# One-bank PSUM units, DMA transposes and row-wise masks in an attention and low-rank FFN layer

**Trace summary.** One profiled execution on the slowest core, in us unless ns is written; L12 is line 12 of the kernel. 1 busy time (PEld: TensorE's weight loads), 2 busy tenths in 40 slices (PEclk: granted clock), 3 DMA queues, 4 the chain that ended last, 5 costly groups with the idle time before them and its releaser, 6 DMA issues.

```text
span 915.1 us, 17546 instructions; the slowest of 8 cores (906.4 to 915.1 us)
## 1 busy us (share of the span) xinstructions
PE 828.3 (91%) x5728; PEld 314.2 (34%) x5728; DVE 557.2 (61%) x635; ACT 540.4 (59%) x762; POOL 142.6 (16%) x186
## 2 busy tenths in 40 slices
PE   3999999999999999999999989999988988888794
PEld 1444333433333333322323333222332323222483
DVE  2647555656676556766668775667776656751715
ACT  1332222466566656577767557778456787666676
POOL 4000000121001014310001530000540000320400
PEclk9999999999999999999999999999999999999997
DMA  8999550010000026001113301113201100503202
GB/s 132 168 173 116 58 91 3 2 25 1 2 1 1 2 50 182 1 1 47 47 47 140 91 2 47 47 66 139 74 1 47 48 1 1 186 1 100 85 2 93
DMA packets 9876, 53.05 MB, mean 58 GB/s; under 512 B 1216, under 2 KB 1216, under 8 KB 6720
## 3 DMA queue, kind: packets, MB, share of 16 engines
q0 software_dynamic: 2592, 17.83, 13.3%
q1 hardware_dynamic: 7200, 34.10, 11.3%
HBM read 61.36 MB, written 12.58 MB: 81 GB/s over the span
## 4 chain that ended last, share of the span: by engine, by line
PE 75%; DVE 8%; ACT 6%; issue 6%; DMA 4%; POOL 1%; DVEq 0%; SPq 0%; ACTq 0%; POOLq 0%
PE PU L552 13%; PE AVP L665 8%; PE PU L536 7%; PE PU L647 7%; PE PU L565 6%; PE AVP L670 5%; PE PU L720 5%; PE PU L651 5%; PE PU L733 4%; PE PU L683 3%; DMA xr<-xr 2%; ACT pt L1003 2%; PE PU L604 2%; PE PU L758 2%; DVE xr L926 2%
## 5 line engine op out<-in xcount | busy, mean ns | idle before, releaser
L1003 ACT ACTIVATE pt<-PU 128x1024 bf16<-128x1024 f32 (+1 forms) x320 | 282.0, 895 | 161.8 <-PE PU L651 152.4
L863 DVE TENSOR_REDUCE mxs<-PU 128x2 f32<-128x1024 f32 x192 | 234.5, 1225 | 146.5 <-PE PU L536 139.1
L1103 POOL TENSOR_SCALAR_AFFINE_SELECT pt<-pt 128x256 bf16<-128x256 bf16 x128 | 53.4, 419 | 590.6 <-ACT pt L1003 589.9
L552 PE MATMUL PU<-x_bf,wqk_bf 128*128 128x512 bf16 x512 | 121.0, 383 | 16.4 <-DMA wqk_bf<-wqk 15.1
L665 PE MATMUL AVP<-pt,v_all 128*64 128x512 bf16 (+3 forms) x640 | 118.8, 369 | 11.2 <-DVE q_all L898 5.0
L647 PE MATMUL PU<-q_all,k_all 64*128 64x512 bf16 (+3 forms) x640 | 115.2, 356 | 11.9 <-ACT pt L1003 4.5
L651 PE MATMUL PU<-negm,c 64*128 64x512 bf16 (+3 forms) x640 | 113.8, 349 | 0.0
L670 PE MATMUL AVP<-pt,ones 128*64 128x512 bf16 (+3 forms) x640 | 112.1, 351 | 0.0
L536 PE MATMUL PU<-k_all,q_all 64*128 64x512 bf16 (+3 forms) x576 | 97.6, 352 | 12.3 <-ACT pt L1003 4.8
L552 PEld LDWEIGHTS PU<-x_bf,wqk_bf 128*128 128x128 bf16 x512 | 46.3, 98 | 75.5 <-issue 26.1
L665 PEld LDWEIGHTS AVP<-pt,v_all 128*64 128x64 bf16 x640 | 36.1, 107 | 101.9 <-issue 94.7
(11 more groups left out here) (97 smaller groups left out, 885.7 us busy)
## 6 DMA issues: line engine op xcount, KB each, us to landing
w<-w SPq DMA_DIRECT2D x12, 1024.0 KB, 6.0
xr<-xr SPq DMA_DIRECT2D x16, 512.0 KB, 8.1
out<-xr SPq DMA_DIRECT2D x16, 512.0 KB, 2.7
x_bf<-xc POOLq DMA_DIRECT2D x4, 1024.0 KB, 41.1
wqk_bf<-wqk POOLq DMA_DIRECT2D x8, 512.0 KB, 25.0
w<-w POOLq DMA_DIRECT2D x1, 4096.0 KB, 97.8
k_all<-w SPq DMA_DIRECT2D x4, 1024.0 KB, 10.7
wv_bf<-wv POOLq DMA_DIRECT2D x2, 1024.0 KB, 46.4
```

Source lines behind the costliest of these rows:

```text
L552: mm = e.matmul(PU[:, lo:lo + 512], wqk_bf[:, o:o + 128], x_bf[:, 4096 * c + 512 * cc:4096 * c + 512 * cc + 512], start=(cc == 0), stop=(c ...
L863: e.reduce_max(partial(p)[:, :, ii, 2 + kc:3 + kc], both(s), axis=AX.X).then_inc(s_ud, 1)
L1003: e.activation(pt[n % NPT][:, :].rearrange("q (h w) -> q h w", h=2)[:, :, 0:w], both(s, w), AF.Exp).then_inc(s_ua, 1)
```

**Timings so far.**

| what | us |
|---|---|
| time, median of 3 runs (range) | 914.88 (914.71 to 917.95) |
| profiled execution, own time | 916.61 |
| its span on the slowest core, core 7 (all cores 906.4 to 915.1) | 915.1 |
| TensorE matmuls busy (share of the span) | 828.3 (91%) |
| VectorE busy | 557.2 (61%) |
| ScalarE busy | 540.4 (59%) |
| GpSimd busy | 142.6 (16%) |
| granted TensorE clock, mean of core 7 | 0.978 |

**Task.**

```
x   = layernorm(x + attention(x) @ w_proj.T)        # 16 heads of 64, causal
x   = layernorm(x + ffn(x))
ffn = (gelu(x @ U1 @ V1 + b1) @ U2) @ V2 + b2       # rank 256, 4096 hidden
# the softmax of attention:
e = exp(a - max(a));  p = e / (sum(e) + 1e-06);  p = p + 1e-08;  p = p / sum(p)
```

**Modification.**

- V (`v`), the projection, P (`u1`), Q (`q2`) and the last product are computed and emptied in units of one bank each, where they took a pair of banks. Chunks 0 to 2 now use the steps `pk` and `v3` that the last chunk had.
- The TensorE transposes `tr` of chunks 0 to 2, and ScalarE's copies behind them, are replaced by one DMA transpose per tile of 128 rows (`td`), issued by SyncE, straight into `q_all`.
- b2 was added by GpSimd. Now VectorE computes `x*rstd + b2` in one operation, and the `v3` step subtracts `mean*rstd` while it adds the product.
- The mask of a diagonal block (`md`) was written by two matmuls over 128 rows; now by four over 64 rows each, with swapped copies of the identity and the mask.
- Each tile's next input rows are loaded right after its own store, where they waited for the stores of all four.
- The cost model of `order()` has other figures, so the static order changes.

```
-BY_DVE = ("md", "mr", "ms", "mf", "nm", "vs", "pj", "u1", "q2", "v2", "pk", "u3", "v3")
-HALVED = ("v", "cv", "pj", "u1", "q2")
-ONE_BANK = ("qk", "nm", "vs", "h", "pk", "u3", "g", "v3")
+BY_DVE = ("md", "mr", "ms", "mf", "nm", "vs", "u1", "q2", "pk", "u3", "v3")
+HALVED = ("cv",)
+ONE_BANK = ("qk", "v", "nm", "vs", "h", "pk", "u1", "q2", "u3", "g", "v3")
...
-    if s[0] in ("st", "mf", "mr", "ms"):
+    if s[0] in ("md", "st", "mf", "mr", "ms"):
         return "rows"
...
-AHEAD, CAP = 250, 1000
-IDLE = {"ACT": 0.5, "DVE": 0.3, None: 0.0}
-WEIGHT = {"tail": 900, "value": 700, "score": 1000, "maximum": 800, "projection": 100}
+AHEAD, CAP = 2250, 6250
+IDLE = {"ACT": 0.1, "DVE": 0.1, None: 0.0}
+WEIGHT = {
+    "tail": (600, 600, 600, 600),
+    "value": (400, 400, 400, 400),
+    "score": (700, 700, 700, 700),
+    "maximum": (500, 500, 500, 500),
+    "projection": (0, 0, 0, 0),
+}
...
+            if s[1] < 4 * LAST:
+                place(("td", s[1]), "SP", end[s], 8000)
...
-                for h in range(2):
-                    lo = col(s, h)
-                    e.matmul(PU[:, lo:lo + 512].rearrange("q (a b) -> q a b", a=4), I_bf[:, :],
-                             M_TL[:, :].unsqueeze(1).broadcast_to([128, 4, 128]),
-                             start=True, stop=False, skip_group_check=True)
+                for one, mask in ((I_bf, M_TL), (I_sw, M_sw)):
+                    for h in range(2):
+                        r, lo = 64 * h, col(s, h)
+                        e.matmul(PU[:, lo:lo + 512].rearrange("q (a b) -> q a b", a=4),
+                                 one[r:r + 64, :],
+                                 mask[r:r + 64, :].unsqueeze(1).broadcast_to([64, 4, 128]),
+                                 start=(one is I_bf), stop=False, skip_group_check=True)
...
             elif kind == "u1":
                 _, c, rt = s
-                if rt == 0:
-                    free(s[:2])
-                    e.wait_ge(s_u1, 16)
-                    e.wait_ge(s_ua, emptied["tr", 4 * c + 3])
-                lo = col(s[:2], rt)
+                free(s)
+                e.wait_ge(s_u1, 16)
+                for t in range(4):
+                    e.wait_ge(s_td[t], 16 * (c + 1))
+                lo = col(s)
...
+                else:
+                    e.wait_ge(s_nb, n_nb[tt])
+                    e.scalar_tensor_tensor(row, PU[:, lo:lo + 512], mr[:, t:t + 1], row,
+                                           ALU.subtract, ALU.add).then_inc(s_ud, 1)
...
-            elif kind == "u1" and s[2] == 1:
-                e.tensor_copy(P_bf[:, :].rearrange("q (h w) -> q h w", h=2),
-                              both(name)).then_inc(s_ud, 1)
...
+            elif kind == "u1":
+                lo, a = col(s), 512 * s[2]
+                e.tensor_copy(P_bf[:, a:a + 512], PU[:, lo:lo + 512]).then_inc(s_ud, 1)
...
-                e.tensor_scalar(xr[t][:, :], xr[t][:, :], mv[:, 2 * t:2 * t + 1], rst[:, t:t + 1],
-                                ALU.subtract, ALU.mult).then_inc(s_nb, 1)
+                if tt == 0:
+                    e.wait_ge(s_b2, 16)
+                e.wait_ge(s_n1, tt + 1)
+                e.tensor_tensor(mr[:, t:t + 1], mv[:, 2 * t:2 * t + 1], rst[:, t:t + 1],
+                                ALU.mult).then_inc(s_mr, 1)
+                e.scalar_tensor_tensor(xr[t][:, :], xr[t][:, :], rst[:, t:t + 1], b2b[:, :],
+                                       ALU.mult, ALU.add).then_inc(s_nb, 1)
...
-            elif kind == "nb":
-                tt = s[1]
-                t = tt % 4
-                if tt == 0:
-                    e.wait_ge(s_b2, 16)
-                e.wait_ge(s_nb, tt + 1)
-                e.tensor_tensor(xr[t][:, :], xr[t][:, :], b2b[:, :], ALU.add).then_inc(s_xb, 1)
...
+            for t in range(4 * (c < LAST)):
+                tt = 4 * c + t
+                e.wait_ge(s_n1, tt + 1)
+                e.dma_start_transpose(
+                    out=q_all[:, :].rearrange("q (a t) -> q a t", a=8)[
+                        :, :, 128 * tt:128 * tt + 128],
+                    in_=H_bf[:, 1024 * t:1024 * t + 1024]).then_inc(s_td[t], 16)
...
-            for t in range(4):
+            for t in range(5):
                 tt = 4 * c + t
...
-            if c < NCH - 1:
-                for t in range(4):
-                    e.wait_ge(s_out[t], 16 * (c + 1))
-                    load_xr(4 * c + 4 + t)
...
+                if t > 0 and c < LAST:
+                    e.wait_ge(s_out[t - 1], 16 * (c + 1))
+                    load_xr(tt + 3)
```

More of the change, by code:

```diff
@@ L28 @@
 NNM = 3
-RESHAPE = 240
+RESHAPE = 230
 FILLED = 750
@@ L95, in tail_steps @@
     for c in range(LAST):
-        out += [("pj", 4 * c + t, hf) for t in range(4) for hf in range(2)]
-        out += [("tr", 4 * c + t) for t in range(4)]
+        out += [("pk", 4 * c + t, hf) for t in range(4) for hf in range(2)]
         out += [("u1", c, rt) for rt in range(2)]
@@ L101, in tail_steps @@
             out += [("q2", c, g, rt) for rt in range(2)]
-        out += [("v2", 4 * c + t) for t in range(4)]
+        out += [("v3", 4 * c + t, hf) for t in range(4) for hf in range(2)]
     a = 4 * LAST
@@ L128, in pe_cols @@
     k = s[0]
-    if k in ("qk", "v", "pj", "q2", "u1", "cv", "pk", "u3"):
+    if k in ("qk", "v", "q2", "u1", "cv", "pk", "u3"):
         return 4096
@@ L141, in drain_cols @@
         return 2 * width(s[2], s[3]) * 1.98 + 400
-    return {"qk": 1420, "v": 2440, "cv": 2440, "h": 1640, "md": 2900, "mr": 3260, "ms": 2230,
-            "mf": 2900, "nm": 1570, "vs": 1000, "pj": 2900, "tr": 2840, "u1": 2900, "q2": 2900,
-            "v2": 2900, "pk": 1650, "v3": 1650, "u3": 1650, "g": 1120}[k]
-AHEAD, CAP = 250, 1000
-IDLE = {"ACT": 0.5, "DVE": 0.3, None: 0.0}
-WEIGHT = {"tail": 900, "value": 700, "score": 1000, "maximum": 800, "projection": 100}
+    return {"qk": 1420, "v": 1420, "cv": 2440, "h": 1640, "md": 2900, "mr": 3260, "ms": 2230,
+            "mf": 2900, "nm": 1570, "vs": 1000, "tr": 2840, "u1": 1650, "q2": 1650,
+            "pk": 1650, "v3": 1650, "u3": 1650, "g": 1120}[k]
+AHEAD, CAP = 2250, 6250
[7 more added lines that the diff above has]
+}
 def order():
+    kinds = ("tail", "value", "score", "maximum", "projection")
     streams = [tail_steps(), value_steps(), score_steps(), maximum_steps(), projection_steps()]
-    weight = [WEIGHT[k] for k in ("tail", "value", "score", "maximum", "projection")]
     at = [0] * len(streams)
@@ L208, in ready @@
             return r
-        if k in ("pj", "pk"):
+        if k == "pk":
             return max(got(("e2", 7, s[1] // 4)), got(("ld", 2)), got(("xc", s[1])) - 4096)
@@ L213, in ready @@
         if k == "u1":
-            return got(("tr", 4 * s[1] + 3))
+            return got(*[("td", 4 * s[1] + t) for t in range(4)])
         if k == "u3":
@@ L217, in ready @@
         if k == "h":
-            r = got(("u1", s[1], 1))
+            r = got(("u1", s[1], 0), ("u1", s[1], 1))
             if s[2] >= 8:
@@ L229, in ready @@
             return got(("ql", 32 * s[1] + 31))
-        if k == "v2":
-            return got(("q2", s[1] // 4, 3, 1))
         if k == "v3":
-            return max(got(("qe", s[1] // 2 % 2)), got(("nb", s[1])) + 6200)
+            done = [("q2", s[1] // 4, 3, rt) for rt in range(2)]
+            if s[1] >= 4 * LAST:
+                done = [("qe", s[1] // 2 % 2)]
+            return max(got(*done), got(("nb", s[1])))
         raise ValueError(k)
@@ L243, in follow @@
             place(("e2",) + s[1:], "DVE", end[s], 1800)
-        elif k in ("pj", "pk") and s[2] == 1:
+        elif k == "pk" and s[2] == 1:
             place(("l1", s[1]), "ACT", end["stats", s[1]], 1500)
-        elif k == "v2" or k == "v3" and s[2] == 1 and s[1] % 4 >= 2:
+        elif k == "v3" and s[2] == 1 and (s[1] < 4 * LAST or s[1] % 4 >= 2):
             place(("l2", s[1]), "ACT", end["stats", s[1]], 1500)
@@ L255, in follow @@
             late = 0 if s[1] < 4 * LAST else 16000 - 4000 * (s[1] % 4)
-            place(("nb", s[1]), "DVE", end[s] + late, 1900)
+            place(("nb", s[1]), "DVE", end[s] + late, 2900)
+            if s[1] < 4 * LAST:
+                place(("td", s[1]), "SP", end[s], 8000)
         elif k == "l2":
@@ L259, in follow @@
         elif k == "n2" and s[1] < 12:
-            place(("xc", s[1] + 4), "POOL", end[s] + 30000, 5600)
+            for t in range(max(0, s[1] % 4 - 1), s[1] % 4 + s[1] % 4 // 3):
+                place(("xc", s[1] // 4 * 4 + 4 + t), "POOL", end[s] + 30000, 5600)
         elif k == "v" and s[1:] == (7, 1):
@@ L289, in order @@
         best = None
+        chunk = streams[2][at[2]][2] if at[2] < len(streams[2]) else LAST
         for i, x in enumerate(streams):
@@ L312, in order @@
             cost = t - busy["PE"] + max(0.0, ahead - AHEAD)
-            score = (cost - IDLE[eng] * min(CAP, max(0.0, -ahead)) - weight[i], i)
+            score = (cost - IDLE[eng] * min(CAP, max(0.0, -ahead)) - WEIGHT[kinds[i]][chunk], i)
```

(99 more changed lines are left out.)

31 lines of the change are left out of this document (13 added, 18 removed).

**Predicted.** TensorE was taken to bound the kernel. From 914.9 us, less 7.3 (transposes) and 5 (masks), plus 2 (DMA landing), less 2 (units, loads, order), gives 902.6, so 903 us was predicted, range 889 to 919.

**Effect.** New time over old: 0.9679, so faster.

The changed kernel takes 886.5 us where the kernel before takes 916.1 us (median of four runs, 914.7 to 918.0): a ratio of 0.9679, with a 95% interval of 0.9665 to 0.9693, so 3.2% faster. The forecast was 903 us, with 889 us as its lower end: 12 us of gain were expected, and 29 to 30 came. Now and then a run of any of these kernels is slower, with one die at a lower clock; such runs are left out of all ratios and of the times of the experiments.

The account below looks back on a forecast made before the run.

Parts of the forecast that it names:

- That TensorE bounds the kernel: Where tails of chunks 0 to 2 are woven into attention, TensorE is busy 90 to 91 us of every 100.
- The transposes, 7.3 us: TensorE transposes cost 9.7 us for 16 tiles; 12 tiles lose theirs, saving 7.3 us.
- The masks, 5 us: Diagonal masks on row halves avoid 0.12 us exposed per change; 32 masks, one or two changes each: 4 to 8, taken 5.
- 2 us for the landing of the DMA transposes: Landing time stands before `u1`, but the next chunk's attention fills TensorE meanwhile; 2 us charged.
- strongest way to the other side: Transposes land in 8.1 us, not 3.4; TensorE waits at `u1`; ends at about 923 us; chance of slower 0.16.
- VectorE's added work, 10 us inside its idle time: Emptying single banks in more instructions and taking over b2 adds some 10 us, inside VectorE's 30% of idle time.
- One-bank units, earlier loads and the new order: They act on TensorE's idle 8.5 to 9.8 us in 100; not readable from rows, credited 2 us.

**Why the prediction was wrong in size.**

The forecast was 903 us (889 to 919); the kernel takes 886.5. The direction was right, and so were two of its sizes. The main cause was put down as a remainder of 2 us.

**That TensorE bounds the kernel: right.** It is busy 91% of the span before and after, and the span fell by 30.7 us as its busy time fell by 22.6.

**The transposes, 7.3 us: right in size.** With the transposes of chunks 0 to 2 put back on TensorE the kernel is 7.3 us slower than the changed one (ratio 0.9759 against 0.9679). That both numbers agree to the tenth is luck: the prediction took the transposes' busy time, and the run shows 5.1 us of columns, with longer waits for the rest.

**The masks, 5 us: right in size, half shown in mechanism.** With the old masks in the same order of steps it is 5.6 us slower (0.9740). That a mask over all 128 rows exposes a gap where TensorE changes from halves to the whole array was right, 0.10 to 0.13 us at each change. But a row mask saves changes only where the step before it is of rows too: the old masks make 28 changes more, with 2.8 us. The other half is not traced to a cause. Both sizes, of transposes and masks, hold in the new order: with the old figures of the order's cost model, all parts of the change together bring 5 us.

**2 us for the landing of the DMA transposes: too much.** They land in 3.1 us, close to the 3.4 us that the order assumed, and TensorE waited for them 0.7 us in the whole run. The prediction's strongest way to the other side, a landing of 8.1 us, did not come about.

**VectorE's added work, 10 us inside its idle time: it costs nothing, but hardly any was added.** VectorE's busy time went from 557.2 to 558.7 us. The bf16 write of the normed rows takes 0.93 us on average where it took 1.51; these 7 us about pay for the b2 adds. Why it is shorter the runs do not show.

**"One-bank units, earlier loads and the new order", credited with 2 us: this step failed.** The prediction looked at TensorE's idle time alone (8.5 to 9.8 us in 100) and said that it could not read this term from rows. But TensorE runs matmuls of three shapes, on the whole array, on its rows in halves and on its columns in halves, and each change of shape costs it 0.10 to 0.13 us beyond the columns that it streams. The new order makes 812 such changes where the old one made 898. On the slowest core that is 13.5 us less at the changes (10.9 in the median of the six cores with all their records), and waits and other gaps fell by 14.8 us (13.6). The time lost at changes is counted as busy time in the profile, so it isn't seen in a busy share of 91%: before, it was 113.5 us, twice TensorE's waits of 53.9 us. The prediction had the price of a change (0.12 us) in hand for the 32 masks and did not multiply it by all the changes; as the order is made on the host, the 86 fewer changes, 10 us, could have been counted ahead.

**The main cause of the gain is the new order, and it is a joint effect.** Of the 29 us, 24 hang on the figures of the cost model that makes the order: with the old figures and everything else of the change, the kernel takes 910.1 us. But the figures are not a gain by themselves: on the kernel before they cost 19 us (934.3 us). With them the order has longer runs of one shape, so fewer changes (812 against 896 with the old figures), and it spreads a chunk's tail (projection, layernorms and FFN) further into the next chunk's attention. That pays while two things hold. Banks must come free in time: with the units put back into two banks, and the figures kept, TensorE's waits grow from 45.4 to 97.5 us, its waits for the emptying of a bank from 23.5 to 76.8 us, and the kernel takes 950.9 us. And chunk 2's tail must still end before attention does: with b2 back on GpSimd and the row loads late, attention ended 8 us sooner than in the changed kernel, but the tail 19 us after it, when nothing was left to run beside it, and the kernel took 920.4 us. In the changed kernel the tail ends 20 us ahead of attention's end, before the change 70 us, and from attention's last scores to the kernel's end it is 78 us in both.

What these runs do not say: what the one-bank units or the loads would be worth with figures chosen for their absence. The two runs with a part undone kept figures that suit the whole; their losses of 65 and 34 us are the cost of that mismatch, and add up to more than the whole gain. Whether b2 or the late loads made the second loss, and which of the figures matters most, was not tried either.

**What to carry to other kernels.**

Where TensorE is shared out among tilings, count the changes of shape in its order and multiply by the price that the timeline shows: they are booked as busy time, so a share of 91% can hide more than the idle time shows. Parts that change buffer sizes and the figures of a scheduler together have to be priced together: here one alone brought 5 us, the other alone lost 19, and both brought 29. In a schedule woven from two streams, look at where the filling stream ends: too early leaves the other one thin, and an end after it runs in the open, with every latency of the border exposed.

**What was not expected of the hardware.**

- A change between whole, row-halved and column-halved matmuls costs TensorE 0.10 to 0.13 us each, in all six directions, at 2.4 GHz; two row pairs follow one another with almost no gap (0.22 us for 512 columns).
- A DMA transpose of 128 x 1024 bf16 (256 KB) from SBUF to SBUF landed 3.1 us after its issue, the load of 512 KB of rows from HBM 4.9 us after.
